# Constant-table multiplications on TensorE inside the long waits of the setup and of the first two groups of a two-layer adaLN FFN kernel

### Which function is being tuned?

```python
# layer 0
styles = w @ (affine_w * gain).T + affine_b
y = clip(einsum('blc,oc->blo', x * styles, weight) * dcoefs + bias, -256, 256)
h = bit_linear(y, w1)             # rows rounded to int8 levels, weights to -1, 0, 1
h = silu(depthwise_conv1d(h, conv_w, conv_b))
x = x + bit_linear(h, w2)
# layer 1
U = (mu @ W_dec + b_dec).reshape(B, 257, 30)     # 30 is the rank
out = einsum('bsd,bde->bse', x, U[:, :-1] @ V) + (U[:, -1] @ V)
h = gelu(einsum('btd,hd->bth', out, absmean(W_fc)), approximate=False)
h = layernorm(h, ln_w, ln_b)
x = x + einsum('bth,dh->btd', h, absmean(W_proj))
```

### Which lines change?

`keep_busy(n, bank)` issues `n` matmuls of the constant table `demod_parts` (128 columns of it as weights, its 256 columns streamed) into a PSUM bank that holds nothing at that place; nobody reads the result, and no semaphore is told. It is called in step -1 (17 and 10 matmuls), step 0 (24 and 10) and step 1 (5, 9 and 13). Three waits are added ahead of calls, so that the bank is free: `wscale_step` 13 in step 0, `l1_tables` 1 and `g_high` 4 in step 1.

```diff
+            def keep_busy(n, bank):
+                for _ in range(n):
+                    nc.tensor.matmul(bank[:, 0:C], demod_parts[:, 0:P], demod_parts[:, :], start=True, stop=True)
...
                 if setup == 1:
                     proj_sums()
+                    pe.wait_ge(l1_tables, 1)
+                    pe.wait_ge(g_high, 4)
                 if setup == -1:
                     decoder_unit(0)
                     decoder_unit(4)
+                    keep_busy(17, pbank[1])
                 fill(4 if b is not None else 3)
                 if d is not None:
                     low_rank(d)
                 fill(2 if b is not None else 3)
+                if setup == 1:
+                    keep_busy(5, pbank[1])
                 if d is not None:
                     spread_z(d)
                 fill(2 if b is not None else 3)
                 if a is not None:
-                    transpose_xq(a, lambda: fill(3))
+                    transpose_xq(a, lambda: keep_busy(9, pbank[1]) if setup == 1 else fill(3))
+                if setup == -1:
+                    keep_busy(10, pbank[1])
                 if setup == 0:
                     weight_total(1)
                     decoder_unit(3)
+                    pe.wait_ge(wscale_step, 13)
+                    keep_busy(24, pbank[0])
                 if d is not None:
                     fc(d, range(4), b is not None)
...
                 if b is not None:
                     if setup == 0:
                         offset_product(range(HC // 2))
+                        keep_busy(10, pbank[0])
+                    if setup == 1:
+                        keep_busy(13, pbank[1])
                     spread_scale(b)
```

### What did one profiled run look like?

How to read it: one execution, slowest core, us unless ns; L and a number is a source line. 1 busy time by engine, 2 the same in 40 slices (tenths; PEclk the granted TensorE clock), 3 DMA queues, 4 the chain that set the end, 5 groups by cost and what they waited for, 6 DMA issues and landing times. The chain is left out here.

```text
span 384.7 us, 5759 instructions
## 1 busy us (share of the span) xinstructions
PE 353.5 (92%) x1922; PEld 294.6 (77%) x1922; DVE 307.0 (80%) x600; ACT 277.7 (72%) x387; POOL 177.3 (46%) x190
## 2 busy tenths in 40 slices
PE   3969969997779999999999999999999999999995
PEld 2848968776458888888878887888788778788885
DVE  2886897998868987998889897989798985984442
ACT  1725993996799669975997689867996799672800
POOL 3035359425769306940596039712941196022131
PEclk9967976999899999999999999999999999999999
DMA  8993009400000003000300021001000010010011
GB/s 245 421 357 136 0 12 345 136 2 0 2 0 2 1 2 109 2 1 2 106 6 0 0 65 46 3 1 34 22 1 2 0 56 1 0 57 0 2 55 55
DMA packets 13564, 21.97 MB, mean 57 GB/s; under 512 B 1760, under 2 KB 10592, under 8 KB 12768
## 3 DMA queue, kind: packets, MB, share of 16 engines
q1 hardware_dynamic: 12960, 21.42, 15.9%
q10 hardware_dynamic: 576, 0.20, 0.2%
HBM read 17.42 MB, written 4.19 MB: 56 GB/s over the span
## 5 line engine op out<-in xcount | busy, mean ns | idle before, releaser
L1402 PE MATMUL pbank<-wst,gelu 128*128 128x258 f32 x512 | 124.9, 384 | 1.6 <-DVE xs L1001 1.5
L1402 PEld LDWEIGHTS pbank<-wst,gelu 128*128 128x128 f32 x512 | 92.5, 190 | 13.4 <-issue 2.0
L439 POOL TENSOR_TENSOR rstd<-ln_stat,minus_half 128x1 f32<-128x1 f32 x32 | 17.9, 561 | 134.2 <-DVE ln_stat L992 134.2
L560 ACT ACTIVATE hid<-cv 128x512 f32<-128x512 f32 x64 | 70.9, 1165 | 0.9 <-DVE cv L899 0.2
L891 DVE SCALAR_TENSOR_TENSOR cv<-hbank,convw_s,cv 128x504 f32<-128x504 f32 x64 | 46.8, 740 | 16.6 <-ACT cv L553 16.4
L553 ACT ACTIVATE cv<-hbank,convb_s,convw_s 128x512 f32<-128x512 f32 x64 | 48.2, 780 | 10.2 <-PE hbank L1282 7.8
L636 ACT ACTIVATE hq<-hq_int 128x1024 bf16<-128x1024 int8 x32 | 36.4, 1138 | 24.5 <-DVE hq_int L938 24.5
L1282 PE MATMUL hbank<-xq_hi,w1q 128*128 128x512 f32 x128 | 44.4, 429 | 4.0 <-DVE cv L899 2.2
L460 POOL TENSOR_TENSOR square_sum<-square_sum,square 128x512 f32<-128x512 f32 x36 | 46.1, 1281 | 2.9 <-POOL square_sum L460 0.5
L899 DVE SCALAR_TENSOR_TENSOR cv<-hbank,convw_s,cv 128x504 f32<-128x504 f32 x64 | 46.8, 734 | 0.0
L1282 PE MATMUL hbank<-xq_lo,w1q 128*128 128x512 f32 x128 | 42.0, 410 | 0.0
(11 more groups left out here) (161 smaller groups left out, 600.0 us busy)
## 6 DMA issues: line engine op xcount, KB each, us to landing
xt_in<-in_x_t SPq DMA_DIRECT2D x8, 512.0 KB, 6.9
xs<-in_x SPq DMA_DIRECT2D x8, 512.0 KB, 7.7
out<-xs SPq DMA_DIRECT2D x7, 512.0 KB, 2.9
xs<-in_dec_w SPq DMA_DIRECT2D x1, 2816.0 KB, 17.1
hid<-in_w_t SPq DMA_DIRECT2D x1, 1024.0 KB, 7.8
xs<-in_dec_w SPq DMA_DIRECT2D x1, 1024.0 KB, 7.2
gelu<-in_w_t SPq DMA_DIRECT2D x1, 1024.0 KB, 9.4
gelu<-in_fc_t SPq DMA_DIRECT2D x1, 1024.0 KB, 10.9
```

Of the source, the lines that this page charges most:

```text
L560: nc.scalar.activation(hid[:, :, c], cv[:, c % 4, :], ACT.Silu).then_inc(silu_done, 1)
L1402: nc.tensor.matmul(pj[:, 0:C + 2], gelu[:, p, c, t * P:(t + 1) * P], wst[:, c, :], start=(c == 0), stop=(c == HC - 1))
```

### How fast was the old version?

| | before |
|---|---|
| median of 3 runs | 386.54 us |
| profiled execution, its own time | 386.52 us |
| its span in the trace | 384.7 us |
| mean granted TensorE clock | 0.969 |
| PE busy | 353.5 us (92%) |
| DVE busy | 307.0 us (80%) |
| ACT busy | 277.7 us (72%) |
| POOL busy | 177.3 us (46%) |

### Faster or slower?

The edit cost 1.5% of the run time.

The changed kernel takes 391.85 us (median of 4 runs, 391.57 to 393.77) against 386.48 us: ratio 1.0148, 95% interval 1.0114 to 1.0182. It is 1.5% slower; its profiled execution took 391.83 us with a span of 390.0 us. The forecast was 384.7 us.

The account below looks back on a forecast made before the run. Up to about 122 us, slow work behind TensorE's waits for VectorE and ScalarE, at clock 0.50, was taken as the bound. Savings 1.5 + 0 + 0.25, about 1.8 us of 386.5, gave 384.7 us, range 382.6 to 387.0.

Parts of the forecast that it names:

- Step -1: 17 and 10 extra matmuls fill TensorE's early waits and keep its clock up; hidden chunks save about 2.3 us, 1.5 counted.
- Step 0: 24 matmuls from around 56 us put off transpose_max about 1.4 us; faster transposes and offset product offset it: about zero.
- Step 1: The scale's spread ends about 0.25 us earlier; faster hidden chunks behind it run into VectorE's quantisation, their gain given back.
- The strongest way to the other side: 24 matmuls at low clock take 5.6 us, early gain lost at VectorE's sum: 388.5 us; slower by over 0.2%: 0.14.

### Why was the prediction wrong?

The prediction was 384.7 us, 1.8 us faster; the kernel took 391.85 us, 5.37 slower. The main cause of the slowdown is a collision of VectorE with GpSimd, not the time that TensorE's extra work takes. The 24 extra matmuls of step 0 (`setup == 0`) hold back the transposes of the hidden maxima (`transpose_max`), and with them the small VectorE steps that make the quantisation's scale from them. Two of these, products of 4 elements per partition with both inputs in SBUF, then come behind the start of GpSimd's two additions (`u_all` plus its bias, 4.28 and 3.60 us), the first by 0.29 us, and wait for them: they take 4.01 and 3.31 us instead of 0.21 each. The quantisation of the hidden values starts 5.27 us late, and the span is 5.3 us longer. With GpSimd's additions made to wait for the scale, and every extra matmul kept, the kernel took 386.19 us instead of 391.85. With the additions moved ahead in the kernel before, and no extra matmul at all, two of the small steps took 3.34 and 3.31 us and the kernel 392.03 us instead of 386.41.

The Trainium skill ("SBUF — State Buffer", section "Who interferes with whom") says that a VectorE instruction with two SBUF inputs contends with a GpSimd instruction that reads SBUF, and that the one that comes second is blocked for the whole of the other. By that rule the traces agree: the product that came 0.29 us behind the start of an addition took 4.01 us and ended with it (64.62 us against 64.60), and with GpSimd idle beside it, in the kernel whose additions wait for the scale, it took 0.16 us. The same section says that a VectorE instruction with at most one SBUF input, outside its two-port modes, is not held up; the quantisation, which reads one input from PSUM, took 4.62 us for four beside GpSimd's additions in the kernel before and 4.59 behind their end in the kernel after. One run goes further than one whole instruction: with each addition issued as 8 pieces, a product was held for 9.57 us, over all 16 pieces. Why is open.

Step by step:

- **Step -1 (`setup == -1`) saves 1.5 us: 2.3 if the clock holds, less if the wait behind the first hidden chunk lets it fall again.** The mechanism was right, and both cases were seen. In the changed kernel the clock stayed at 1.00 behind a wait of 0.99 us, and the kernel was 2.27 us ahead at 50 us. (The 17 and 10 matmuls took 2.28 and 1.43 us, 0.13 to 0.14 each and not the 0.117 of the forecast, which the waits could hold.) With these 27 matmuls alone the kernel took 384.68 us, ratio 0.9961 (0.9939 to 0.9983), a gain of 1.7 us; in its trace the same wait was followed by a clock of 0.61 and 0.53 in the next two stretches of 2 us, and the lead at 50 us was 1.15 us.
- **Step 0 sums to zero: the transposes start about 1.4 us later, and faster work behind them gives it back.** This step failed. From the start of VectorE's first step on the hidden maxima to the start of its quantisation the kernel went from 2.27 us ahead to 5.27 us behind, 7.54 us where the sum had nothing. A smaller part is TensorE's: against the early gain the transposes came 2.85 us late and not 1.4, since the 24 matmuls took 5.10 us, at a clock of 0.50 nearly to their end. With the additions held back, so that nothing collides, the same stretch still went from 2.48 us ahead to 1.10 ahead, 1.38 us. The rest, some 6 us, is the collision. The prediction treated the chain behind the transposes as a fixed length: it had the durations of VectorE's steps from the kernel before, and did not ask which engine runs beside them once they move. GpSimd's additions started 1.8 us behind the last product in the kernel before; TensorE's delay plus GpSimd's own early gain of 2.25 us (62.57 to 60.32) used that up. With only the 24 matmuls removed the kernel took 385.20 us, ratio 0.9969 (0.9952 to 0.9986).
- **Step 1 saves 0.25 us by an earlier spread of the scale, and the faster hidden chunks run into VectorE.** The second half held. The spread of the scale was 0.20 us shorter (0.65 against 0.85), but the quantisation behind it started no earlier: 24.33 us behind the second product of the group before, against 24.30. From one group's second product to the next group's it is 40.91 us before and 40.92 after.
- **The strongest way to the other side: the clock stays low under the 24 matmuls (5.6 us instead of 2.8), the early gain is lost, and the time is 388.5 us.** The matmuls did last 5.10 us. As a price it was 3.4 us short, because the collision behind them was not seen. Nor do its terms give 388.5: 2.8 us more for the matmuls and the early gain of 1.5 us, on top of 384.7, are 389.0.

How close the collision was depended on half a microsecond. The 24 matmuls took 5.10 us in the changed kernel, and 4.60, 4.79 and 5.33 us in the traces of three variants, each begun at a granted clock of 0.50; the clock was back at 1.00 at about 57.0 us where they took 4.60 and at 58.1 us where they took 5.10. At 4.60 us the first product started 0.16 us ahead of GpSimd's additions and took 0.21 us; at 5.10 it started 0.29 us behind them. The Trainium skill ("TensorE: Matmul & The Clock Gate", section "What's actually happening") says that the gate's rhythm is not tied to the kernel's start and the moment of the rise varies from run to run. The four lengths agree with that. It also fits kernels that sit at the edge: the 24 matmuls alone in the kernel before gave 383.88, 389.67, 394.95 and 396.56 us in four runs. That it is the clock's rise that decides between these is argued from the lengths and not shown run by run.

What stays open: whether the 24 matmuls are worth anything once the collision is avoided. Without them the ratio is 0.9969 (0.9952 to 0.9986), with them and the held-back additions 0.9986 (0.9959 to 1.0012); the intervals overlap. The two traces show no gain from them: between the two points named under step 0 the first kernel lost 1.17 us of its lead and the second 1.38, and the second lost 0.9 us more in step 1, where its clock fell at 112 us. The extra matmuls of step 1 were not tried alone.

### What carries over to other kernels?

When a change moves a stretch of small VectorE steps, lay GpSimd's timeline beside it before summing: note each VectorE instruction with two SBUF inputs, the next long GpSimd instruction, and the distance between them. Here 1.8 us of distance was the whole reserve. A wait of TensorE takes fewer extra matmuls than it would at full speed if the clock has fallen: 10 of them took 1.43 us with the clock up (0.14 each), 24 took 5.10 behind its fall (0.21 each), in a wait of 1.86 us. A smaller number was not tried. The 27 ahead of the first hidden chunk paid; the 24 delayed what came next. A semaphore that makes GpSimd's long, unhurried work wait for the scale removed the loss.

### What did the runs show of the hardware?

- A VectorE product held up by GpSimd shows in the trace as a long busy time (4.01 us for 128x4), not as a wait, so the lists of waits name the product as the cause (TensorE's wait of 2.59 us for `h_stat`).
- In one trace shorter GpSimd instructions were no remedy when they followed each other without a gap: a product that arrived 0.29 us behind the first of 16 pieces of about 0.68 us waited 9.57 us for all of them. Between the two whole additions (4.28 and 3.60 us) it was otherwise: VectorE was held to the end of the first, did a reciprocal (0.18 us), and its next product was held to the end of the second.
- Short GpSimd instructions hold VectorE too. A small step (128x4, two SBUF inputs) that came behind the start of a scaling of 0.48 us took 0.42 us, to the scaling's end. The two products took 0.21 us beside the scalings in the kernel before and 0.16 us with GpSimd idle.
- The same PE wait of 0.98 to 0.99 us, behind the same matmuls, left the clock at 1.00 in the changed kernel and was followed by 0.61 and 0.53 in the kernel with the first 27 extra matmuls alone. The stretch from 48 to 51 us of the changed kernel, with PE busy in short pieces between waits, was followed by a clock of 0.50 for about 7 us although PE was busy throughout from 51 us.
